# Graph attention over 8192 nodes: the four tiles of a mask word become four neighbouring nodes

### What does this kernel compute?

```python
Wh = x @ W
e = leaky_relu((Wh @ a[:128])[:, None] + (Wh @ a[128:])[None, :], 0.2)
mask = (adj > 0) | eye(8192)
alpha = softmax(where(mask, e, -9e15), axis=1)
out = layernorm(x + alpha @ Wh)          # eps 1e-5
```

### What does the change do?

Nodes are numbered (n b h r a) in place of (n b a h r): the tile index a inside a word, formerly 64 nodes apart, is now the fastest, so that the four tiles of a word are four neighbouring nodes. The same numbering is used for rows and columns.

- `mask` reads 128 neighbouring words and writes 128 neighbouring bytes; before, it read in steps of 64 words (four of them), and wrote neighbouring bytes.
- `transpose_mask` reads and writes its 512 words in order; before, it permuted blocks of 32.
- Each load of `adj` still has 512 pieces of 1 KB (the call in `load_adj` is the same), in another order of rows: a partition's 16 rows were 2 MiB apart in memory and neighbouring partitions 32 KiB; now a partition has four rows 8 MiB apart, for each of four that are 32 KiB apart, and neighbouring partitions are 128 KiB apart.
- `x` and the output move four neighbouring rows (2 KB) in one piece instead of 512 B each.
- The diagonal and the branch for a wide range of scores follow the numbering.

```diff
     nodes = dict(b=Q, a=G, h=H, r=S)
-    x_rows = x_dram.rearrange("(n b u r) d -> r n b u d", b=Q, u=G * H, r=S)
-    out_rows = out_dram.rearrange("(n b a h r) d -> r n b h a d", **nodes)
-    adj_rows = adj_dram.rearrange("(n b a h r) j -> r n h (b a) j", **nodes)
-    adj_tile_rows = adj_dram.rearrange("(n b a h r) j -> r n b h a j", **nodes)
+    x_rows = x_dram.rearrange("(n b h r a) d -> r n b h (a d)", **nodes)
+    out_rows = out_dram.rearrange("(n b h r a) d -> r n b h (a d)", **nodes)
+    out_tile_rows = out_dram.rearrange("(n b h r a) d -> r n b h a d", **nodes)
+    adj_rows = adj_dram.rearrange("(n b h ra) j -> ra n h b j", b=Q, h=H, ra=P)
+    adj_tile_rows = adj_dram.rearrange("(n b h r a) j -> r n b h a j", **nodes)
     def quadrant(b):
         return slice(b * S, (b + 1) * S)
...
             def store(n, h):
                 sp.wait_ge(o_ready, n * H + (h + 1))
                 for b in range(Q):
-                    sp.dma_start(out_rows[:, bass.ds(n, 1), b, h, :, :], o_sb[quadrant(b), :, :]).then_inc(o_out, 16)
+                    sp.dma_start(out_rows[:, bass.ds(n, 1), b, h, :],
+                                 o_sb[quadrant(b), :, :].rearrange("p a d -> p (a d)")).then_inc(o_out, 16)
             def group(n, h):
                 spread_rho(n, h)
...
             for n in range(NS):
                 for b in range(Q - 1):
-                    sp.dma_start(x_sb[quadrant(b), n, :, :], x_rows[:, n, b, :, :]).then_inc(x_in[n], 16)
+                    sp.dma_start(x_sb[quadrant(b), n, :, :].rearrange("p (h a) d -> p h (a d)", h=H),
+                                 x_rows[:, n, b, :, :]).then_inc(x_in[n], 16)
             for c in range(NC):
                 if c == AR:
...
         @block.gpsimd
         def _(pool):
             def load_x(n):
-                pool.dma_start(x_sb[quadrant(Q - 1), n, :, :], x_rows[:, n, Q - 1, :, :]).then_inc(x_last_in[n], 16)
+                pool.dma_start(x_sb[quadrant(Q - 1), n, :, :].rearrange("p (h a) d -> p h (a d)", h=H),
+                               x_rows[:, n, Q - 1, :, :]).then_inc(x_last_in[n], 16)
             load_x(0)
             nc.gpsimd.memset(ident[:, :], 0.0).then_inc(zeroed, 1)
...
                     for k in pieces:
                         b, h, a = k // (H * G), k // G % H, k % G
                         pool.dma_start(diag[quadrant(b), h * G + a:RT:H * G],
-                                       bass.AP(tensor=adj_dram.tensor, offset=(((b * G + a) * H + h) * S) * (N + 1),
-                                               ap=[[N + 1, S], [CH * (N + 1), NS], [1, 1]])).then_inc(diag_in, 16)
+                                       bass.AP(tensor=adj_dram.tensor, offset=((b * H + h) * (S * G) + a) * (N + 1),
+                                               ap=[[G * (N + 1), S], [CH * (N + 1), NS], [1, 1]])).then_inc(diag_in, 16)
             early = 12
             load_diagonal(range(early))
...
                                         ALU.mult).then_inc(mean_ready, 1)
                 pool.wait_ge(mean_ready, g + 1)
                 nc.gpsimd.tensor_tensor(y[:, :, :], y[:, :, :],
-                                        x_sb[:, bass.ds(n, 1), h:G * H:H, :].rearrange("p n a d -> p (n a) d"),
+                                        x_sb[:, bass.ds(n, 1), h * G:(h + 1) * G, :].rearrange("p n a d -> p (n a) d"),
                                         ALU.add).then_inc(y_ready, 1)
             add_residual(0, 0, 0)
...
             def mask(slot, w, rows=slice(0, Q * G)):
-                bits = adj_sb[:, slot, :, :].bitcast(i32).rearrange("p m (a h r) -> p h m r a", a=G, h=H)[:, w]
-                words = mask_sb[:, (slot * H + w) % MR, :].rearrange("p (m r a) -> p m r a", r=S, a=G)
-                return nc.scalar.activation(words[:, rows, :, :], bits[:, rows, :, :], ACT.Relu, scale=MASK_SCALE)
+                bits = adj_sb[:, slot, :, :].bitcast(i32).rearrange("p m (h ra) -> p h m ra", h=H)[:, w]
+                words = mask_sb[:, (slot * H + w) % MR, :].rearrange("p (m ra) -> p m ra", ra=P)
+                return nc.scalar.activation(words[:, rows, :], bits[:, rows, :], ACT.Relu, scale=MASK_SCALE)
             act.wait_ge(adj_in[0], 16 * Q)
             for k in range(G):
...
                 if not (first and w < MT):
                     dve.wait_ge(pt_ready, g * RT + p * PAIR + (w - MT + 1) * G)
-                nc.vector.transpose(mask_t[:, w % MT, :].rearrange("p (a b i) -> p b a i", a=G, b=Q),
-                                    mask_sb[:, w % MR, :].bitcast(u32).rearrange("p (b a r) -> p b a r", a=G, b=Q)
-                                    ).then_inc(mask_t_ready, 1)
+                nc.vector.transpose(mask_t[:, w % MT, :], mask_sb[:, w % MR, :].bitcast(u32)).then_inc(mask_t_ready, 1)
             nc.vector.memset(rho_col[:, RT:P], 0.0)
             nc.vector.memset(eps_sb[:, :], EPS).then_inc(consts_ready, 1)
...
             dve.wait_ge(o_ready, NG - 1)
             for a in range(G):
                 last = nc.vector.scalar_tensor_tensor(out=y[:, a, :], in0=num[:, a, 0:D], scalar=rden[:, a:a + 1],
-                                                      in1=x_sb[:, NS - 1, a * H + H - 1, :], op0=ALU.mult, op1=ALU.add)
+                                                      in1=x_sb[:, NS - 1, (H - 1) * G + a, :], op0=ALU.mult, op1=ALU.add)
             last.then_inc(y_ready, 1)
             row_stats(NG - 1)
             dve.wait_ge(stats_ready, NG)
...
                     pe.wait_ge(xt_ready, g - TR + 1)
                 for a in range(G):
                     last = nc.tensor.transpose(tr[g % TR][:, a * P:(a + 1) * P],
-                                               x_sb[:, g // H, a * H + g % H, :], ident[:, :])
+                                               x_sb[:, g // H, g % H * G + a, :], ident[:, :])
                 last.then_inc(xt_psum, 1)
             def project_x(g):
```

More of the change, by code:

```diff
@@ L298, in _ @@
                         for b in range(Q):
-                            sp.dma_start(out_rows[:, bass.ds(n, 1), b, h, a, :],
+                            sp.dma_start(out_tile_rows[:, bass.ds(n, 1), b, h, a, :],
                                          w_o[quadrant(b), :]).then_inc(w_out, 16)
@@ L665, in wide_tile @@
                 s_i, t_i, adj_ii = st[:, 0, bass.ds(r, 1)], st[:, 1, bass.ds(r, 1)], diag[:, bass.ds(r, 1)]
-                x_i = x_sb[:, bass.ds(n, 1), a * H + h, :].rearrange("p n d -> p (n d)")
+                x_i = x_sb[:, bass.ds(n, 1), h * G + a, :].rearrange("p n d -> p (n d)")
                 base = r * W_OWN
@@ L709, in _ @@
             W_OWN = 19
-            t_row_tiles = t_row.rearrange("p (n b a h r) -> p n h a b r", **nodes)
+            t_row_tiles = t_row.rearrange("p (n b h r a) -> p n h a b r", **nodes)
             is_wide = dve.value_load(wide[0:1, 0:1], min_val=0, max_val=1)
```

### What does the profiler show before the change?

One profiled execution on the slowest core, in us unless ns is written; L12 is line 12 of the kernel. 1 busy time (PEld: TensorE's weight loads), 2 busy tenths in 40 slices (PEclk: granted clock), 3 DMA queues, 4 the chain that ended last, 5 costly groups with the idle time before them and its releaser, 6 DMA issues.

```text
span 1068.0 us, 25243 instructions
## 1 busy us (share of the span) xinstructions
PE 982.0 (92%) x8392; PEld 972.8 (91%) x8392; DVE 936.5 (88%) x1591; ACT 999.6 (94%) x357; POOL 85.8 (8%) x94
## 2 busy tenths in 40 slices
PE   7388979899999999999999999999898998999896
PEld 7288969899999989989899999989898998999896
DVE  3398979899898989899898989989898998989795
ACT  3478999999999999999999999999999999999990
POOL 4084000000000000000000000000000000000000
PEclk9789989999999999999999999999999998999998
DMA  9999999999999999999999999999999999999930
GB/s 208 220 209 231 332 260 295 285 256 303 236 323 257 303 285 268 305 239 317 256 300 275 275 306 240 307 255 305 271 279 303 241 310 246 318 260 286 292 68 12
DMA packets 290176, 281.32 MB, mean 263 GB/s; under 512 B 11296, under 2 KB 287968, under 8 KB 290144
## 3 DMA queue, kind: packets, MB, share of 16 engines
q1 hardware_dynamic: 153152, 145.55, 55.9%
q10 hardware_dynamic: 135584, 134.30, 49.7%
q0 software_dynamic: 1408, 1.08, 0.6%
HBM read 276.66 MB, written 4.23 MB: 263 GB/s over the span
## 4 chain that ended last, share of the span: by engine, by line
PE 50%; ACT 17%; issue 16%; DVE 6%; DMA 4%; ACTq 3%; SPq 2%; DVEq 1%; POOL 0%; POOLq 0%
PE acc L782 50%; ACT mask_sb L387 16%; DMA adj_sb<-in_adj_dram 4%; DVE pt L543 4%; ACTq L232 3%; SPq L261 2%; DVE mask_t L486 1%; DVE num L555 0%; ACT std L416 0%; DVE rstd L579 0%; ACT o_sb L423 0%; DVEq L622 0%; DVEq L537 0%; DVE stats L569 0%; ACT pt L373 0%
## 5 line engine op out<-in xcount | busy, mean ns | idle before, releaser
L782 PE MATMUL acc<-whv,pt 128*128 128x129 f32 (+1 forms) x8192 | 953.2, 280 | 54.8 <-DVE pt L543 47.2
L782 PEld LDWEIGHTS acc<-whv,pt 128*128 128x128 f32 x8192 | 946.1, 197 | 62.2 <-issue 50.9
L387 ACT ACTIVATE mask_sb<-adj_sb 128x2048 uint8<-128x2048 int32 (+1 forms) x258 | 967.5, 3993 | 13.3 <-DMA adj_sb<-in_adj_dram 11.8
L543 DVE SCALAR_TENSOR_TENSOR pt<-rho,q,mask_t 128x512 f32<-128x512 uint8 (+1 forms) x1023 | 733.3, 766 | 18.1 <-issue 6.4
L486 DVE STREAM_TRANSPOSE mask_t<-mask_sb 128x512 uint32<-128x512 uint32 x256 | 179.9, 703 | 7.4 <-ACT mask_sb L387 7.2
L348 POOL TENSOR_TENSOR y<-num,rden 128x512 f32<-128x512 f32 x15 | 15.6, 1040 | 862.7 <-DVE rden L564 862.7
L579 DVE RECIPROCAL rstd<-std 128x4 f32<-128x4 f32 x16 | 2.8, 178 | 59.6 <-ACT std L416 59.6
L500 DVE COPY whv<-acc 128x260 f32 x32 | 13.7, 429 | 26.0 <-PE acc L754 25.7
L373 ACT COPY pt<-acc 128x512 f32<-128x512 f32 x16 | 9.4, 586 | 27.4 <-PE acc L743 13.8
L754 PE MATMUL acc<-w_ext,pt 128*128 128x130 f32 x128 | 19.4, 300 | 12.3 <-ACT pt L373 12.3
L754 PEld LDWEIGHTS acc<-w_ext,pt 128*128 128x128 f32 x128 | 17.7, 214 | 12.9 <-ACT pt L373 12.9
(11 more groups left out here) (44 smaller groups left out, 24.0 us busy)
## 6 DMA issues: line engine op xcount, KB each, us to landing
adj_sb<-in_adj_dram ACTq DMA_DIRECT2D x256, 512.0 KB, 10.0
adj_sb<-in_adj_dram SPq DMA_DIRECT2D x256, 512.0 KB, 9.5
out_dram<-o_sb SPq DMA_DIRECT2D x64, 64.0 KB, 7.2
rho<-rho_dram SPq DMA_DIRECT2D x15, 256.0 KB, 8.2
x_sb<-in_x_dram SPq DMA_DIRECT2D x24, 128.0 KB, 9.5
x_sb<-in_x_dram POOLq DMA_DIRECT2D x8, 128.0 KB, 6.3
diag<-in_adj_dram POOLq DMA_DIRECT2D x32, 1.0 KB, 7.2
w_ext<-in_L_gnn_W_dram ACTq DMA_DIRECT2D x1, 64.0 KB, 2.7
```

The costliest lines, as they stand in the source:

```text
L387: return nc.scalar.activation(words[:, rows, :, :], bits[:, rows, :, :], ACT.Relu, scale=MASK_SCALE)
L543: nc.vector.scalar_tensor_tensor(out=pt[:, k % PR, :], in0=rho_ps[:, :] if from_psum else rho[:, bass.ds(g * GR, GR)], scalar=q[:, bass.ds ...
L782: mm = nc.tensor.matmul(acc[h][a][:, 0:DE], pt[:, k % PR, a * P:(a + 1) * P], whv[:, bass.ds(p * PAIR + k, 1), 0:DE].rearrange("p t d -> p ...
```

### How fast was the old version?

| what | before |
|---|---|
| time, median of 3 runs | 1067.93 us (1067.46 to 1068.06) |
| span of the profiled execution | 1068.0 us |
| busy: TensorE / VectorE / ScalarE / GpSimd | 982.0 / 936.5 / 999.6 / 85.8 us |
| DMA in all | 281.32 MB in 290176 packets, mean 263 GB/s |
| chain that ended last | TensorE 50%, ScalarE 17%, issue 16%, VectorE 6%, DMA 4% |
| first mask begins | 37.88 us |
| sums of the last group are taken | 1057.22 us |

### What was predicted before the run?

The prediction took TensorE as the new floor, 256 x 3.57 = 914 us; with a start of about 52 and an 11 us tail this gave 977, plus 8 for loads 985 us, between 962 and 1045.

### Faster or slower?

The edit saved 7.5% of the run time.

The changed kernel takes 988.6 us (987.15 to 988.71) against 1067.99 us: a ratio of 0.925, 95% interval 0.9237 to 0.9263. The profiled execution took 988.67 us, its span is 986.8 us.

The account below looks back on a forecast made before the run.

Parts of the forecast that it names:

- ScalarE was the nearest limit: Main loop before the change: 256 mask activations at 3993 ns each, never idle, slowed by reading words 256 bytes apart.
- The prediction's bound for the new mask: ScalarE's mask with contiguous reads: at most 4 x 586 ns = 2.34 us, from the copy of 512 neighbouring elements.
- the gain shows at the start of a group: Group boundary: frees VectorE's 3.60 us wait for the standard deviation, queued behind masks, and TensorE's following 2.37 us for numerators.
- TensorE is the new floor: Main loop after the change: TensorE sets the pace, one word every 3.57 us, 256 x 3.57 = 914 us.
- The start, put at 52 us: Before TensorE's main loop: halved opening masks and 2 KB packets for x bring its start from 56.63 to about 52 us.
- The 8 us added for loads in every group: Adjacency loads: 22 us at 209 GB/s, the rest at 347, give 58 us a group; 8 us added to the sum.
- the new row order of the loads could be slow: Adjacency loads: 209 GB/s throughout, so 281.32 MB take 1346 us; chance one in five.

### Why was the prediction right, and which terms were off?

The main cause: the mask activation used to read words 256 bytes apart, and in the changed kernel it reads neighbours. Its time fell from 3993 to 1896 ns. With this read alone put in order in the kernel before, the time fell from 1068.5 to 995.7 us, 73 of the 79 us; with this read alone put back into the old order in the changed kernel, it was 1063.3 us.

**That ScalarE was the nearest limit, because of the order of its reads: right.** From 200 to 900 us it was busy 700.00 of 700 us before and 396 after. The prediction's bound for the new mask, 2.34 us, was four times a copy of 512; 1.90 us was measured. Masks with different orders of reading in one kernel show where the cost lies: 1.91 us in order, 2.12 at a step of 8 bytes, 4.00 at 16 bytes, and no more (3.77 to 3.99) at 32, 64, 128 and 256 bytes. The Trainium skill (Advanced Engine Details and Errata, "Memory Cachelines") says that SBUF has lines of 16 bytes and that each needs two hits for full speed; these numbers agree but for the 0.21 us that a step of 8 bytes still cost, with two words of a line used at that step and one at 16. The Trainium skill (ScalarE: Activation LUTs, "What ACT_TABLE_LOAD costs") gives 186 ns and 0.833 ns an element for an activation with immediate scale and bias; an estimate by it is 1.89 us, and the trace agrees with 1.89 to 1.91 us.

**That the gain shows at the start of a group, where VectorE stood 3.60 us for the standard deviation: half right.** That wait did go (59.6 us over the kernel before, 1.6 after). But it was a symptom: with the square root left out of the old kernel, so that there was nothing to wait for, the time was still 1058.1 us. ScalarE stayed full, and VectorE's waits turned into 101 short ones for masks, 45.4 us from 200 to 900 us. What counts is ScalarE's load in all: 16 masks at a distance of about 3.75 us (each begins shortly before the one before it has ended) and the outputs, 62 us a group, against TensorE's 57. Two masks in a row of the kernel before begin 7.50 us ahead of the next (timeline: start us, duration us, engine, line, instructions):

```profile
504.86 7.83 ACT L387 ACTIVATE mask_sb<-adj_sb 128x2048 uint8<-128x2048 int32 x2
...
512.36 4.00 ACT L387 ACTIVATE mask_sb<-adj_sb 128x2048 uint8<-128x2048 int32 x1
```

**That TensorE is the new floor, 256 words at 3.57 us: right.** From 200 to 900 us it had no gap, and 6269 passes in 700 us are 3.57 us a word, 915 us for 256.

**The start, put at 52 us: mis-sized.** The prediction moved the start of the main loop from 56.63 to 52 us, for the faster masks at the start and the larger pieces of x together; it was 45.70, 11 us earlier instead of 5. The step that failed is the share of x: with x alone in 512 B pieces in the changed kernel, the main loop began at 54.99 us, 9 us later, and the time was 994.3 us. SyncE spent 17.2 us issuing x in small pieces, against 11.8, and the first loads of `adj` stood behind them in its queue.

**The 8 us added for loads in every group: wrong place.** The prediction took 22 us of each group at 209 GB/s and the rest at 347, and got 58 us a group against TensorE's 57. By these figures its 16.8 MB take 57 us, so the 8 us do not follow from them. From 200 to 900 us masks waited 7.0 us for loads, and TensorE not at all. The loop took 930.4 us, 16 more than 915, and nearly all of it fell before 200 us: from 45 to 200 us TensorE made 1240 passes, where at its later pace 155 us hold 1388. About half of the 148 that are missing fall between 75 and 90 us (62 passes in these 15 us, at a granted clock of 0.77): a mask had stood 17.44 us for a load, and TensorE then stood 5.10 us (timeline):

```profile
78.67 1.91 ACT L392 ACTIVATE mask_sb<-adj_sb 128x2048 uint8<-128x2048 int32 x1 [17.44 <-DMA adj_sb<-in_adj_dram]
...
82.10 48.78 PE L785 MATMUL acc<-whv,pt 128*128 x408 [5.10 <-DVE pt L546]
```

No run takes the other half apart. So a load did cost time, but early, not in every group. In the sum the start was 6 us too late and the loop 8 us too short, and that the two nearly cancel is luck: 985 predicted, 988.6 measured. The sum was also one of the span, which in the changed kernel is 1.9 us shorter than the time.

**That the new row order of the loads could be slow: it was not.** The prediction gave it one chance in five to keep the loads at 209 GB/s throughout. With the old order put back alone in the changed kernel the time was 987.5 us, and the new order alone brought no loss to be seen beside it. The mean rate rose from 263 to 285 GB/s because the kernel asked for more: from 200 to 900 us it was 304 GB/s with either order. The Trainium skill (DMA: Bandwidth & Descriptors, "Latency and other measured facts") reports lower rates at large power-of-two row pitches, for copies between HBM tensors; here the loads with either order (steps of 2 MiB; steps of 8 MiB and 32 KiB) ran at those 304 GB/s, and TensorE had no gap.

### What carries over to other kernels?

Suspect first the engine that is busy without a gap for the whole loop, whatever the chain of waits names: a wait at one place can be a symptom, and removing it can move the gap, as it did here. When an operation costs clearly more per element than a plain copy on the same engine (1.95 ns against 1.14 here), look at the byte step of its innermost read; a new numbering of the data that makes the read contiguous cost nothing here, as loads and stores could follow it. Where no numbering does it, try to strew the writes rather than the reads: with bytes written 4 apart a mask took 2.50 us here, with words read 256 bytes apart 3.87.

### What was not expected of the hardware?

- A byte write with a step of 4 cost ScalarE 2505 ns for 2048 elements, 31% over contiguous writes (1911), while the same permutation on the read side cost 3874.
- Among strewn reads the step of 16 words was a little cheaper (3771 ns) than those of 4 and 8 words (4004 and 3991); no run explains it.
- TensorE's granted clock fell after gaps. In the kernel before, 4 us that begin 0.65 us after a gap of 2.37 us had a mean of 0.57 of full speed, a mix of its two levels, 1.2 and 2.4 GHz (view by stretches):

```profile
519.00:523.00 4.00, 4.00 (x22) 3.71 (x21) 4.00 (x7) 4.00 (x2) 0.00 (x0) 0.57 1.04 198
```

  With the square root left out, gaps were at most 0.9 us and the clock was 1.00 from 200 to 900 us; the time was still 1058.1 us, so whatever the clock cost the kernel before is within those 10 us.
